# Splitting the 176 rows of each expert's w2 into 96 + 80 instead of 88 + 88

## What was changed

The two pieces of the hidden dimension are of 96 and 80 rows. w2 lies in DRAM as 176 plain rows of 1 KB, and each piece is loaded by a DMA of its own, 96 partitions and 80 partitions. The transposes and matmuls take the pieces by their sizes; the semaphore of a slot counts two DMAs.

```diff
-IH = INTER // 2
+ICH = [(0, 96), (96, INTER - 96)]
+IH = ICH[0][1]
...
-                sp.dma_start(w2[:, slot, :, :], w2_t[bass.ds(e, 1)].rearrange("a p k n -> p (a k) n")).then_inc(w2_in[slot], 16)
+                for k, (lo, m) in enumerate(ICH):
+                    sp.dma_start(w2[0:m, slot, k, :], w2_t[bass.ds(e, 1), lo:lo + m, :].rearrange("a p n -> p (a n)")).then_inc(w2_in[slot], 16)
...
-                for k in range(2):
-                    last = nc.tensor.transpose(ehT_ps[slot % 2][:, k, :], eh[:, slot % 2, k * IH:(k + 1) * IH], ident[:, :])
+                for k, (lo, m) in enumerate(ICH):
+                    last = nc.tensor.transpose(ehT_ps[slot % 2][0:m, k, :], eh[:, slot % 2, lo:lo + m], ident[:, :])
...
-                pe.wait_ge(w2_in[slot], (rounds + 1) * 16)
+                pe.wait_ge(w2_in[slot], (rounds + 1) * 32)
...
-                for k in range(2):
-                    last = mm(ey_ps[slot % 2], ehT[0:IH, slot % 2, k, :], w2[:, slot, k, :], start=(k == 0), stop=(k == 1))
+                for k, (lo, m) in enumerate(ICH):
+                    last = mm(ey_ps[slot % 2], ehT[0:m, slot % 2, k, :], w2[0:m, slot, k, :], start=(k == 0), stop=(k == 1))
...
-        "w2_t": w2.transpose(0, 2, 1).reshape(E, 2, IH, D).transpose(0, 2, 1, 3),
+        "w2_t": w2.transpose(0, 2, 1),
```

## What the kernel has to compute

```python
logits = xf @ gate_w.T                                   # 64 experts, top 6
gate_vals, idx = jax.lax.top_k(softmax(logits), TOPK)
xe = xpad[buf]                                           # 128 rows for each expert
h = silu(einsum('ecd,eid->eci', xe, w1)) * einsum('ecd,eid->eci', xe, w3)   # i = 176
ye = einsum('eci,edi->ecd', h, w2)
routed = ...  # ye times the gate value, added into the rows of the tokens
z = silu(xf @ sw1.T) * (xf @ sw3.T) @ sw2.T              # shared expert, i = 352
out = x + routed + z
```

## Where the time went without the edit

| what | value |
|---|---|
| median of 3 runs | 450.03 us (445.94 to 462.84) |
| span of the profiled execution | 456.7 us |
| TensorE matmul busy | 360.0 us (79%) |
| VectorE / ScalarE / GpSimd busy | 294.2 / 204.7 / 257.7 us |
| moved by DMA | 85.70 MB, 58759 packets |

### One profiled run, no edit

One profiled execution on the slowest core, in us unless ns is written; L12 is line 12 of the kernel. 1 busy time (PEld: TensorE's weight loads), 2 busy tenths in 40 slices (PEclk: granted clock), 3 DMA queues, 4 the chain that ended last, 5 costly groups with the idle time before them and its releaser, 6 DMA issues. The chain is left out here.

```text
span 456.7 us, 9450 instructions
## 1 busy us (share of the span) xinstructions
PE 360.0 (79%) x2451; PEld 323.2 (71%) x2451; DVE 294.2 (64%) x879; ACT 204.7 (45%) x472; POOL 257.7 (56%) x229
## 2 busy tenths in 40 slices
PE   2799999999799867777767767767776766899785
PEld 2699998998689756666656556656665655789685
DVE  5578999999994644555556555655455554534965
ACT  1755675667355334344444344444443443433311
POOL 5255434545333476566677766676666656643851
PEclk9979999999999987788899897998788899889999
DMA  7845356051008587788899888788888878538995
GB/s 234 264 114 175 108 163 232 0 193 60 2 24 280 185 206 199 179 215 199 218 228 230 226 212 210 216 212 207 204 212 218 205 208 202 104 44 254 358 337 170
DMA packets 58759, 85.70 MB, mean 188 GB/s; under 512 B 9232, under 2 KB 41328, under 8 KB 58736
## 3 DMA queue, kind: packets, MB, share of 16 engines
q1 hardware_dynamic: 46448, 66.53, 46.2%
q0 software_dynamic: 12288, 18.88, 22.1%
HBM read 58.92 MB, written 26.48 MB: 187 GB/s over the span
## 5 line engine op out<-in xcount | busy, mean ns | idle before, releaser
L490 POOL DMA_INDIRECT acc_dram<-front,wi x64 | 102.9, 1607 | 68.3 <-ACT front L658 37.0
L975 DVE COPY front<-bank 88x256 f32<-88x256 f32 x64 | 26.9, 421 | 89.9 <-PE bank L1234 89.6
L481 POOL DMA_INDIRECT front<-rows_dram,ri x64 | 70.1, 1096 | 24.3 <-issue 14.9
L1213 PE MATMUL bank<-ident,front 128*128 128x128 f32 x128 | 29.7, 318 | 67.6 <-DMA front<-rows_dram,ri 65.9
L1213 PEld LDWEIGHTS bank<-ident,front 128*128 128x128 f32 x128 | 17.4, 157 | 84.4 <-DMA front<-rows_dram,ri 60.9
L1243 PE MATMUL bank<-w,front 88*128 88x256 f32 x256 | 76.2, 426 | 0.6 <-issue 0.6
L896 DVE TENSOR_TENSOR ylo<-w,yhi 128x352 fp32r<-128x352 f32 x128 | 66.3, 520 | 6.2 <-ACT yhi L631 3.6
L1117 PE MATMUL bank<-yhi,sw13hi 128*128 128x256 f32 (+3 forms) x192 | 57.4, 299 | 8.1 <-DVE hf L820 8.1
L1243 PEld LDWEIGHTS bank<-w,front 88*128 88x128 f32 x256 | 54.7, 221 | 6.1 <-issue 0.8
L648 ACT CAST yhi<-bank 128x256 fp32r<-128x256 f32 x64 | 24.0, 375 | 72.2 <-PE bank L1213 71.9
L1117 PE MATMUL bank<-yhi,sw13lo 128*128 128x256 f32 (+3 forms) x192 | 54.5, 284 | 0.0
(11 more groups left out here) (125 smaller groups left out, 821.2 us busy)
## 6 DMA issues: line engine op xcount, KB each, us to landing
w<-w_t SPq DMA_DIRECT2D x64, 352.0 KB, 4.7
w<-w_t SPq DMA_DIRECT2D x64, 176.0 KB
back<-acc_dram SPq DMA_DIRECT2D x12, 512.0 KB, 7.8
acc_dram<-zeros SPq DMA_DIRECT2D x11, 512.0 KB, 6.3
x_all<-x SPq DMA_DIRECT2D x8, 512.0 KB, 5.8
rows_dram<-front SPq DMA_DIRECT2D x8, 512.0 KB, 3.1
out<-x_all SPq DMA_DIRECT2D x7, 512.0 KB, 8.0
acc_dram<-x_all SPq DMA_DIRECT2D x5, 512.0 KB, 5.8
```

What stands on the lines that cost most here:

```text
L481: pool.indirect_dma_start(xe[:, slot, :], None, rows_dram, bass.IndirectOffsetOnAxis(ri[:, slot, 0:1], 0), bounds_check=N - 1, oob_is_err= ...
L490: pool.indirect_dma_start(acc_dram[a], bass.IndirectOffsetOnAxis(wi[:, slot, 0:1], 0), ey[:, slot, :], None, bounds_check=N + CAP - 1, oob ...
L975: nc.vector.tensor_copy(ehT[0:IH, slot % 2, :, :], ehT_ps[slot % 2]).then_inc(s["ehT_done"], 1)
L1213: last = nc.tensor.transpose(xeT_ps[slot % 2][:, k, :], xe[:, slot, k * P:(k + 1) * P], ident[:, :])
```

## Expected

The prediction took a loop of latencies in the expert loop, with no engine full, to set the pace. Its one term, a gain of 7 us from the even spread of w2, led to 443 us, range 434 to 452.

## Measured

Run time went up by 4.6%.

The changed kernel took 469.17 us (median of 4 runs, 465.11 to 471.56), the kernel before in the same comparison 456.43 us (445.94 to 463.52): slower, by a ratio of 1.0463 with a 95% interval of 1.0304 to 1.0623. By the medians the ratio is 1.028, and against the 17 runs of before in the next comparison (459.08 us) 1.022.

A forecast was written before the change was run, and what follows sets the result against it.

The forecast's parts named there:

- The step that failed: Expert loop: TensorE unchanged in count and columns, SyncE's queue issues 64 more DMAs; no time given for either.
- The spread: w2 loads: busiest DMA engine loses 1 to 5 KB per expert, 3 to 15 us over 64 experts; 7 us taken.
- The rival: w2 loads: 88 more small packets cost 0.25 us per expert, kernel takes 466 us; chance of slower 0.08.
- the sum: w2 packets: 46 ns per KB and engine, a 2 KB row taken as twice that, so bytes and not packets count.
- The loop of latencies: Expert loop, 64 turns of roughly 3.5 us: no engine full; gather landing of 4.5 us paid about once in three experts.

## Afterwards

### Why the prediction was wrong

The prediction was 443 us, from 450.03: an even spread of w2 over the 16 DMA engines was to take work off the busiest ones. The kernel took 469.17 us. The base was low by luck: 450.03 us is the median of three runs, and larger sets of the kernel before had 458.1 to 460.7 us. So only 10 to 13 of the 19 us above that base are the change (459.08 us with 17 runs, 456.43 with four).

**The main cause.** The second DMA per expert makes SyncE issue w13 about 0.5 us later (1.07 instead of 0.59 us after w2). A delay of w13 by about 0.4 us, with no DMA added, took the kernel before from 460.18 to 468.63 us, and with w13 issued between the two DMAs of w2 the changed kernel took 458.49 us, no more than before. In the changed kernel TensorE's waits for gathered rows are fewer and longer: in the same 220 us of the loop 17 of 3.4 us in the mean instead of 28 of 2.2 us. After such waits the clock is granted at 1.2 instead of 2.4 GHz; its mean there is 0.80 instead of 0.87, and over the whole kernel TensorE is busy 9.5 us longer with the same 2451 matmuls, while the span grew by 13.1 us. With unread matmuls inserted ahead of the wait (the filler) the clock stayed at 0.99, no wait reached 3 us, and the same delay cost nothing (433.34 us without it, 432.86 with it).

**The step that failed** is the one that passed over the issues: it said that on TensorE nothing changes and that the queue of SyncE issues 64 more DMAs, and gave neither a term. It asked what a DMA costs the engines that carry it, and not what it puts back behind it in the queue, nor what longer waits do to the matmuls' own time. The first was worth 8.4 us when it was brought about alone. And TensorE's work was taken as fixed; it is not, as the same matmul of 352 columns took 0.49 us in one turn and 0.32 us in the next.

**The spread: right in mechanism, too large.** The forecast held that the old DMA of 88 rows leaves some engines with more bytes than others. The packets of 4 bytes on SyncE's queue, read as completions, fit 11 for each DMA of w2 before and 16 for each new one. The Trainium skill, DMA: Bandwidth & Descriptors, section on why a DMA increments its semaphore by 16, gives the rule (the largest common divisor up to 16), and the counts agree with it. The term was put at 7 us. The even spread in a single DMA measured 5.5 us less than before, but by six runs that reach from 441.44 to 460.77 us; in the changed kernel with w13 between the two DMAs it was 1.7 us, with an interval that includes no change (0.9921 to 1.0029), and with the clock held by filler 433.91 against 433.34 us, nothing. So the bytes on the busiest engine do not set the pace of the filled loop, and without filler what they are worth, between nothing and some 6 us, was not settled.

**The rival had the time but not the reason.** It said that small packets might cost more per byte and gave 466 us. That it came near is luck: it stood on the low base, too. With packets of 1 KB alone, in one DMA, the kernel took 461.80 us against 459.08, within the spread, and a 1 KB packet of w2 took 57.6 ns and a 2 KB packet 114.0 ns. As the sum had it, bytes count and not packets.

**The loop of latencies**, as the thing that sets the pace, was read rightly: gathers land 4.8 instead of 4.5 us after their issue, and GpSimd's wait for ScalarE to take out the down matmul's result grew from 33.8 to 49.7 us. Three sizes in it were off: a turn took 4.0 us and not 3.5, the DMA engines were 0.83 busy in the mean of those 220 us and 0.93 only in the fullest 20, and a wait for gathered rows came about once in two turns (28 in the 55 turns of those 220 us) and not once in three. What was missed is that the loop contains its own amplifier. The Trainium skill, TensorE: Matmul & The Clock Gate, section on HAM oscillation, describes it: waits for a DMA between groups of matmuls throttle the clock, so that the next group starts slow. The trace agrees, with a granted clock of 0.50 behind a wait of 3.31 us.

**What stays open.** How the loss is shared between slower matmuls and longer waits is not settled. Per turn of 14 matmuls in the 220 us, TensorE was busy 2.90 us and idle 1.07 in the kernel before, and 3.14 and 1.17 in the changed one, so that slower matmuls make up about two thirds. But with w13 delayed alone it was 3.03 and 1.15, and with w13 between the two DMAs 3.01 and 0.95: between these two executions the loss is all waiting, at clocks of 0.83 and 0.84. The filler takes away the low clock and the long waits together, and so doesn't part them.

Why half a microsecond of w13 regroups the waits was only argued: the transfer then falls on the gathers. For it speaks that w2 with half the bytes may come a microsecond later for nothing (457.53 against 458.10 us by the medians), and that without the bytes of w13 the waits shrink to 0.8 us and the kernel to 416.69 us. Against a simple collision speaks that twice the delay cost no more than one (466.54 us, by four runs from 457.48 to 475.68). With the bytes of w13 left out, the delay still seemed to cost some 3 us, within the spread. With the filler the changed kernel took 440.23 us, 6.9 us above the filled kernel before. Its executions with a clock of 0.983 or 0.984 took 435.17 to 438.69 us, where the filled kernel before took 433.34 and 437.05 us at 0.987; so a cost of its own of a few us is not excluded, and no run of it held the clock throughout.

**A version that beats both:** the kernel before with six unread matmuls of 256 columns per expert ahead of the wait for gathered rows, 433.34 us, 0.9496 of before (0.9385 to 0.9607).

### What to carry to other kernels

An extra DMA on a shared issuing queue delays whatever stands behind it; look at that transfer first, and put the urgent one between the pieces. Where TensorE's busy time changes and its instructions don't, read the granted clock: in a loop paced by latency a small delay can be paid a second time in slower matmuls. Such a loop can be worth filling with useless matmuls, and a number for a DMA effect of a few microseconds that was measured while the clock moves is worth little.

### What had not been expected of the hardware

- Work added to the fullest engine made the kernel 5% faster: 372 more matmuls, and 24.8 us less, at a clock of 0.99 instead of 0.87 in the loop.
- The cost of the delay did not grow with the delay: 8.4 us for some 0.4 us of it, and 8.4 us for twice that, by the medians of four runs each, the latter 18 us apart.
- Leaving out the bytes of w13 gave back 42 us, far more than the engines' time to move them: 60 experts x 352 KB at the 46 ns per KB and engine that 1 KB rows showed at the end of the kernel (16 x 1.09 / 379) make 60 x 1.0 us on 16 engines (an estimate), and those transfers ran beside other work. Part of it may be the clock, which stayed at 1.00 in that loop: with the bytes in place and the clock held at 0.99 by unread matmuls the kernel took 433.34 us.
